# Self-attention phase: reciprocal of the row sums taken in PSUM, projections in other slots, weights loaded at once and split by two engines

## The diff under test

The two sets of transposes, the copy of the sums, the spread of the inverses and their tiles go. VectorE takes the reciprocal of the 128 x 512 sums in the bank itself, 128 columns in each of four slots, and multiplies in the fifth. Projections stand in other slots: K ends one slot earlier; of each group's 16 slots (kt, j), those without a projection were the four with j = 3 and are now (1, 0), (1, 2), (1, 3) and (2, 3). The high half of x is now made by ScalarE, the low half by GpSimd (by VectorE for the first batch). Weights are loaded, without waiting for raw buffers, into the three buffers of the exponentials; ScalarE makes their high halves, VectorE the low ones, K2's after the first slots.

```diff
+WEIGHTS = (Q, K, K2)
+
+LANDED = (16 * (GROUPS + 2), 16 * GROUPS, 16 * (2 * GROUPS + 2))
+
+NORM = TILES + 1
...
-def self_projection(kt, j):
-
-    i = 3 * kt + j + 6
-    return 2 + i // 12, i % 12
+PROJECTED = {(0, 0): (2, 7), (0, 1): (2, 8), (0, 2): (2, 9), (0, 3): (2, 10), (1, 1): (2, 11), (2, 0): (3, 0),
+             (2, 1): (3, 1), (2, 2): (3, 2), (3, 0): (3, 3), (3, 1): (3, 4), (3, 2): (3, 5), (3, 3): (3, 6)}


-        if j < 3:
-            on, i = self_projection(kt, j)
+        if (kt, j) in PROJECTED:
+            on, i = PROJECTED[kt, j]
             if 0 <= g + on < NG:
...
-                pe.wait_ge(s.dve_norm, 2 * d)
+                pe.wait_ge(s.dve_sh, min(d + 2, NG))
+                pe.wait_ge(s.dve_norm, NORM * d)
             for jj in range(PER):
                 done = pe.matmul(sh.bank[6][rows_of(jj), :], sh.ones[:, :], s.added[:, jj, :],
                                  start=True, stop=True, skip_group_check=True)
             done.then_inc(s.pe_tot, 1)
-        if kt == 1 and j == 3 and 0 <= g - 1 < NG:
-            d = g - 1
-            pe.wait_ge(s.act_tot, 2 * d + 1)
-            for k in range(TILES):
-                done = pe.transpose(sh.bank[6][:, tile_of(k)], s.total[:, tile_of(k)], sh.ident[:, :])
-            done.then_inc(s.pe_t1, 1)
-        if kt == 2 and j == 1 and 0 <= g + 1 < NG:
+        if kt == 2 and j == 2 and 0 <= g + 1 < NG:
             d, n16 = g + 1, PER * TILES
             pe.wait_ge(s.dve_max, n16 * (d + 1))
             if g >= 1:
-                pe.wait_ge(s.dve_norm, 2 * (g - 1) + 1)
+                pe.wait_ge(s.dve_norm, NORM * g)
             else:
                 pe.wait_ge(s.dve_k, g + 3)
             pe.transpose(sh.bank[6][0:n16, 0:P], s.negmax[d % 2][:, :], sh.ident[:, :]).then_inc(s.pe_sh, 1)
-        if kt == 2 and j == 3 and 0 <= g - 1 < NG:
-            d = g - 1
-            pe.wait_ge(s.act_tot, 2 * d + 2)
-            pe.wait_ge(s.dve_sh, min(d + 3, NG))
-            for k in range(TILES):
-                done = pe.transpose(sh.bank[6][:, tile_of(k)], s.total[:, tile_of(k)], sh.ident[:, :])
-            done.then_inc(s.pe_t2, 1)
...
+    if g == 0:
+        pe.wait_ge(s.dve_w, GROUPS * WEIGHTS.index(which) + c + 1)
+        if which == Q:
+            pe.wait_ge(s.dve_xt, c + 1)
     if c == 0:
-        if g == 0:
-            pe.wait_ge(s.dve_w, 2 * GROUPS * (which + 1))
         if which == Q:
             if h == 0:
-                pe.wait_ge(s.dve_xt, 2 * GROUPS * (b + 1))
+                if b > 0:
+                    pe.wait_ge(s.pool_xt, GROUPS * b)
             if g > 0:
                 pe.wait_ge(s.act_k2, 2 * g - 1)
         elif which == K2:
             pe.wait_ge(s.dve_q, 2 * g + 2)
-        elif g - 3 >= 1:
-            pe.wait_ge(s.dve_norm, 2 * (g - 3))
...
 def self_scalar(act, s, second, third, sh):
+    for c in range(GROUPS):
+        act.wait_ge(s.raw_landed[c], 16)
+        act.activation(s.xt_hi[0][:, c, :], s.raw[c][:, :], ACT.Copy).then_inc(s.act_xt, 1)
+    for i in range(2 * GROUPS):
+        self_weight_high(act, s, i)
     act.wait_ge(s.dve_bias, 2)
     for n in SELF_SLOTS:
         g, kt, j = split_slot(n)
+        if g == -2 and kt == 0 and j == 2:
+            for i in range(2 * GROUPS, 3 * GROUPS):
+                self_weight_high(act, s, i)
...
-        if kt == 0 and j == 2 and 0 <= g + 2 < NG:
+        if kt == 0 and j == 1 and 0 <= g + 2 < NG:
             d = g + 2
...
-        if kt == 1 and j == 1 and 0 <= g - 1 < NG:
-            act.wait_ge(s.pe_tot, g)
-            if g >= 2:
-                act.wait_ge(s.pe_t2, g - 1)
-            act.activation(s.total[:, :], sh.bank[6][:, :], ACT.Copy).then_inc(s.act_tot, 1)
-        if kt == 1 and j == 2 and 0 <= g - 1 < NG:
-            act.wait_ge(s.pe_pv, TILES * g)
-            if g >= 2:
-                act.wait_ge(s.dve_norm, 2 * (g - 1))
-            act.activation(s.y_raw[:, :], sh.bank[4][:, :], ACT.Copy).then_inc(s.act_raw, 1)
-        if kt == 2 and j == 0 and 0 <= g < NG:
-            act.wait_ge(s.pool_mask, TILES * g + 1)
-            if g >= 1:
-                act.wait_ge(s.pe_tot, g)
-            act.activation(s.added[:, :, 0:P], s.pt[TILES * g % 3][:, :, 0:P], ACT.Copy).then_inc(s.act_copied, 1)
-        if kt == 1 and j == 3 and 0 <= g + 2 < NG:
+        if kt == 1 and j == 2 and 0 <= g + 2 < NG:
             d = g + 2
             ka = s.memory[:, 1, 1:SEQ]
             act.wait_ge(s.pe_k2, d + 1)
             act.activation(ka, sh.bank[7][:, 0:SEQ - 1], ACT.Tanh, bias=bias_column(s, K2, d), scale=KSCALE).then_inc(s.act_k2, 1)
             act.wait_ge(s.act_k2, 2 * d + 1)
             act.activation(ka, ka, ACT.Copy, bias=1.0).then_inc(s.act_k2, 1)
-        if kt == 2 and j == 1 and 0 <= g - 1 < NG:
-            act.wait_ge(s.dve_norm, 2 * (g - 1) + 1)
-            act.activation(s.total[:, :].rearrange("p (a r) -> p a r", r=HEAD_DIM),
-                           s.inverse[:, :].unsqueeze(2).to_broadcast([P, TILES * PER, HEAD_DIM]),
-                           ACT.Copy).then_inc(s.act_tot, 1)
-        if kt == 2 and j == 2 and 0 <= g + 1 < NG:
+        if kt == 1 and j == 2 and 0 <= g - 1 < NG:
+            act.wait_ge(s.pe_pv, TILES * g)
+            if g >= 2:
+                act.wait_ge(s.dve_norm, NORM * (g - 1))
+            act.activation(s.y_raw[:, :], sh.bank[4][:, :], ACT.Copy).then_inc(s.act_raw, 1)
+        if kt == 2 and j == 0 and 0 <= g < NG:
+            act.wait_ge(s.pool_mask, TILES * g + 1)
+            if g >= 1:
+                act.wait_ge(s.pe_tot, g)
+            act.activation(s.added[:, :, 0:P], s.pt[TILES * g % 3][:, :, 0:P], ACT.Copy).then_inc(s.act_copied, 1)
+        if kt == 2 and j == 3 and 0 <= g + 1 < NG:
             d = g + 1
...
+        if kt == 3 and j == 3 and GROUPS <= g + 7 < NG:
+            x = g + 7
+            b, c = divmod(x, GROUPS)
+            act.wait_ge(s.raw_landed[c], 16 * (b + 1))
+            if b >= 2:
+                act.wait_ge(s.pe_k2, GROUPS * (b - 1))
+            act.activation(s.xt_hi[b % 2][:, c, :], s.raw[c][:, :], ACT.Copy).then_inc(s.act_xt, 1)
     arrive(act, sh.self_done)
+
+
+def self_weight(s, i):
+
+    which, c = WEIGHTS[i // GROUPS], i % GROUPS
+    return c, slice(which * DIM, which * DIM + DIM), s.pt[i // GROUPS][:, c, :]
+
+
+def self_weight_high(act, s, i):
+    c, cols, raw = self_weight(s, i)
+    act.wait_ge(s.w_landed[i // GROUPS % 2], LANDED[i // GROUPS])
+    act.activation(s.w_hi[:, c, cols], raw, ACT.Copy).then_inc(s.act_w, 1)
+
+
+def self_weight_low(dve, s, i):
+    c, cols, raw = self_weight(s, i)
+    dve.wait_ge(s.act_w, i + 1)
+    dve.tensor_tensor(s.w_lo[:, c, cols], raw, s.w_hi[:, c, cols].bitcast(F32), ALU.subtract).then_inc(s.dve_w, 1)
...
 def self_vector(dve, s, second, third, cw, sh):
     dve.wait_ge(sh.const, CONSTS)
-    dve.wait_ge(s.bias_landed, 32)
+    for c in range(GROUPS):
+        dve.wait_ge(s.act_xt, c + 1)
+        dve.tensor_tensor(s.xt_lo[0][:, c, :], s.raw[c][:, :], s.xt_hi[0][:, c, :].bitcast(F32),
+                          ALU.subtract).then_inc(s.dve_xt, 1)
+    for i in range(GROUPS):
+        self_weight_low(dve, s, i)
+
+    dve.wait_ge(s.act_w, GROUPS)
     dve.tensor_scalar(s.bias[:, K2 * GROUPS:], s.bias[:, K2 * GROUPS:], KSCALE, None, ALU.mult).then_inc(s.dve_bias, 1)
     dve.tensor_scalar(s.bias_relu[:, :], s.bias[:, Q * GROUPS:(Q + 1) * GROUPS], -RELU, None, ALU.mult,
                       ).then_inc(s.dve_bias, 1)
+    for i in range(GROUPS, 2 * GROUPS):
+        self_weight_low(dve, s, i)
     dve.wait_ge(s.dve_bias, 2)
-    for c in range(GROUPS):
-        self_split_x(dve, s, c)
-    for i in range(3 * GROUPS):
-        which, c = divmod(i, GROUPS)
-        hi, lo = (w[:, c, which * DIM:which * DIM + DIM] for w in (s.w_hi, s.w_lo))
-        dve.wait_ge(s.raw_landed[c], 16 * (which + 2))
-        dve.tensor_copy(hi, s.raw[c][:, :]).then_inc(s.dve_w, 1)
-        dve.wait_ge(s.dve_w, 2 * i + 1)
-        dve.tensor_tensor(lo, s.raw[c][:, :], hi.bitcast(F32), ALU.subtract).then_inc(s.dve_w, 1)
     for n in SELF_SLOTS:
         g, kt, j = split_slot(n)
+        if g == -2 and kt == 0 and j == 3:
+            for i in range(2 * GROUPS, 3 * GROUPS):
+                self_weight_low(dve, s, i)
...
-        if kt == 0 and j == 3 and 0 <= g + 2 < NG:
+        if kt == 0 and j == 2 and 0 <= g + 2 < NG:
...
-        if kt == 2 and j == 0 and 0 <= g - 1 < NG:
+        k = PER * kt + j - PER - 1
+        if 0 <= k < TILES and 0 <= g - 1 < NG:
+            sums = sh.bank[6][:, tile_of(k)]
+            dve.wait_ge(s.pe_tot, g)
+            dve.reciprocal(sums, sums).then_inc(s.dve_norm, 1)
+        if k == TILES and 0 <= g - 1 < NG:
             d = g - 1
-            dve.wait_ge(s.pe_t1, d + 1)
-            if d >= 1:
-                dve.wait_ge(s.act_tot, 2 * d)
-            dve.reciprocal(s.inverse[:, :], sh.bank[6][:, :].rearrange("p (a r) -> p a r", r=HEAD_DIM)[:, :, 0],
```

(62 more changed lines are left out.)

## The program it belongs to

```python
qk = x @ w_attn.T + b_attn
q, k = jnp.split(qk, 2, axis=-1)
q, k, v = (_heads(q), _heads(k), _heads(x))
scores = jnp.einsum('bhqd,bhkd->bhqk', q, k) * scale
scores = jnp.where(causal, scores, -jnp.inf)
y_ar = jnp.einsum('bhqk,bhkd->bhqd', jax.nn.softmax(scores, axis=-1), v)
...
k2 = _heads(x[:, :-1] @ w_k2.T + b_k2)
qa = -jax.nn.leaky_relu(-q2 * scale, negative_slope=0.02)
ka = jax.nn.sigmoid(k2 * scale * 0.02)
```

## The kernel as it stood

| | |
|---|---|
| time, median of 3 runs | 1937.26 us (1931.61 to 1937.35) |
| the profiled execution's own time | 1930.76 us |
| its span | 1928.9 us, 30405 instructions |
| busy: TensorE, VectorE, GpSimd, ScalarE | 1764.2, 1227.2, 1049.0, 979.4 us |
| chain that ended last, by engine | TensorE 70%, VectorE 9%, DMA 5%, GpSimd 4%, ScalarE 4% |
| TensorE busy from 20 to 40 and 40 to 60 us | 16.03 and 12.77 us |
| TensorE busy from 650 to 700 us, where the phase ends | 41.40 us |

### One profiled run, no edit

How to read it: one execution, slowest core, us unless ns; L and a number is a source line. 1 busy time by engine, 2 the same in 40 slices (tenths; PEclk the granted TensorE clock), 3 DMA queues, 4 the chain that set the end, 5 groups by cost and what they waited for, 6 DMA issues and landing times.

```text
span 1928.9 us, 30405 instructions
## 1 busy us (share of the span) xinstructions
PE 1764.2 (91%) x10698; PEld 1119.2 (58%) x10698; DVE 1227.2 (64%) x2723; ACT 979.4 (51%) x1913; POOL 1049.0 (54%) x713
## 2 busy tenths in 40 slices
PE   4899999999999888999988899999999999999886
PEld 3666666666666546877753346464554646455444
DVE  6565665665665536766767576767767676776642
ACT  1455555555555542432445455555655555565543
POOL 1344544444545453644557577666666756666652
PEclk9999999999999979999999999999999999999998
DMA  5545545545545444566625534433343343333100
GB/s 166 146 126 143 159 122 151 152 126 151 147 123 139 129 166 138 170 214 170 187 78 152 132 85 110 115 97 102 94 109 103 103 120 95 104 94 96 59 22 22
DMA packets 166498, 237.24 MB, mean 123 GB/s; under 512 B 21318, under 2 KB 72518, under 8 KB 166348
## 3 DMA queue, kind: packets, MB, share of 16 engines
q1 hardware_dynamic: 166348, 235.31, 44.1%
HBM read 91.57 MB, written 41.94 MB: 69 GB/s over the span
## 4 chain that ended last, share of the span: by engine, by line
PE 70%; DVE 9%; DMA 5%; POOL 4%; ACT 4%; issue 4%; SPq 3%; POOLq 0%; ACTq 0%; DVEq 0%
PE bank L1485 9%; PE bank L163 7%; PE bank L164 5%; PE bank L165 5%; PE bank L1367 5%; PE bank L1434 5%; PE bank L1335 4%; PE bank L1307 4%; PE bank L320 4%; PE bank L253 4%; PE bank L307 3%; POOL cross_added L1777 3%; SPq L628 2%; DVE bank L1625 2%; PE bank L272 2%
## 5 line engine op out<-in xcount | busy, mean ns | idle before, releaser
L1317 DVE TENSOR_REDUCE cross_negmax<-bank 128x1 f32<-128x512 f32 x512 | 342.2, 678 | 210.8 <-PE bank L1307 206.8
L464 DVE CUSTOM_DVE_ANT_0 bank<-bank,future 128x128 f32<-128x128 f32 (+3 forms) x512 | 251.2, 502 | 254.4 <-PE bank L307 251.7
L1554 ACT ACTIVATE cpt<-bank 128x512 f32<-128x512 f32 x512 | 299.8, 595 | 210.7 <-PE bank L1335 207.6
L370 ACT ACTIVATE pt<-bank 128x256 f32<-128x256 f32 (+3 forms) x512 | 218.8, 436 | 281.3 <-PE bank L253 276.4
L1777 POOL TENSOR_TENSOR cross_added<-cross_added,cpt 128x2048 f32<-128x2048 f32 x64 | 292.2, 4566 | 53.5 <-ACT cpt L1554 53.3
L534 POOL TENSOR_SCALAR_AFFINE_SELECT pt<-pt 128x512 f32<-128x512 f32 x128 | 81.2, 635 | 376.9 <-ACT pt L370 376.8
L1307 PE MATMUL bank<-cqk 96*128 96x512 f32 x512 | 260.6, 513 | 22.4 <-DVE cross_negmax L1317 12.0
L1335 PE MATMUL bank<-cqk 98*128 98x512 f32 x512 | 228.5, 447 | 27.4 <-ACT cpt L1554 18.8
L1777 POOL TENSOR_TENSOR cross_added<-cpt,cpt 128x2048 f32<-128x2048 f32 x32 | 146.4, 4576 | 183.5 <-ACT cpt L1554 183.5
L163 PE MATMUL bank<-xt_hi,w_hi 128*128 128x512 f32 x384 | 168.5, 439 | 26.2 <-DVE w_lo L451 16.8
L253 PE MATMUL bank<-qk 98*128 98x256 f32 (+2 forms) x512 | 180.7, 356 | 8.1 <-DMA qk<-self_shift 6.7
(11 more groups left out here) (176 smaller groups left out, 3501.1 us busy)
## 6 DMA issues: line engine op xcount, KB each, us to landing
qk<-stage SPq DMA_DIRECT2D x384, 128.0 KB, 2.4
cqk<-cstage SPq DMA_DIRECT2D x384, 128.0 KB, 2.4
scratch_memory<-memory SPq DMA_DIRECT2D x32, 512.0 KB, 3.8
ma<-scratch_memory SPq DMA_DIRECT2D x32, 512.0 KB, 3.9
raw<-in_x_t SPq DMA_DIRECT2D x32, 256.0 KB, 3.0
v<-in_x SPq DMA_DIRECT2D x32, 256.0 KB, 3.2
scratch_y_ar<-y_ar SPq DMA_DIRECT2D x32, 256.0 KB, 2.4
my_ar<-scratch_y_ar SPq DMA_DIRECT2D x32, 256.0 KB, 4.6
```

The lines of the kernel that those rows point to most:

```text
L464: dve.tensor_tensor_reduce(out=scores, in0=scores, in1=sh.future[:, SEQ - P * (qt + 1):SEQ], scale=-1.0, scalar=-NEG, op0=ALU.add, op1=ALU ...
L1317: dve.reduce_max(s.negmax[gm % 2][:, col:col + 1], max_bank(sh, m)[:, :], AX, negate=True).then_inc(s.dve_max, 1)
L1554: act.activation(s.pt[step % 3][:, j, :], sh.bank[2 + n % 2][:, :], ACT.Exp, scale=SCALE_CROSS).then_inc(s.act_exp, 1)
```

## Forecast, written ahead of the run

TensorE was taken to bound the self-attention phase. From 1937 us, 60 removed from TensorE, 32 of stalls added and 6 off the start gave about 1903 us, range 1874 to 1930.

## Measured

Faster: a run takes 1.8% less time than it did.

The changed kernel takes 1900.87 us (median of 4 runs, 1898.91 to 1902.05) against 1935.42 us for the kernel before in the same comparison: a ratio of 0.9823, with a 95% interval of 0.9803 to 0.9843, or 34.6 us less. The profiled execution's span fell from 1928.9 to 1898.0 us, by 30.9 us.

What follows compares the result with a forecast made beforehand.

Steps and rivals of the forecast that it cites:

- TensorE bounds the phase, so its time counts: Middle of self-attention: TensorE busy 192.1 of 200 us, VectorE 124; matmul time removed counts unless another engine becomes slower.
- Removed, 40.5 us of transposes: Self-attention groups: two transpose sets of the row sums leave TensorE, 19.7 and 20.8 us busy time in 32 groups.
- The wait of the sum matmul goes: Self-attention groups: key projection ends one slot earlier, so most of the sum matmul's 17.7 us wait should go.
- VectorE's four reciprocals fit: Each self-attention group: reciprocals add 3.8 us, the x split leaves; VectorE's total still fits about 20 us.
- The reciprocals and ScalarE's passes together stall TensorE about 1 us per group: Consecutive slots, two without projection: reciprocals and ScalarE's passes before the next exponential stall TensorE, 32 us in all.
- 6 us at the start: Before the first projection matmul: loads issued at once and weight split shared by two engines take 6 us off.
- The way to a slower kernel: Late product holds TensorE at the maxima's transpose over 3 us per group; near 1967 us; chance of slower 0.12.
- The net forecast for the steady groups: Self-attention groups: about 60 us removed from TensorE, less 32 us of new stalls.

Runs made afterwards that it cites:

- new start: Kernel before, with weights loaded at once into the exponentials' buffers and split by two engines: 1926.53 against 1928.97 us, ratio 0.9989.

## Looking back

### Why the prediction came out near the time

The change made the kernel 34.6 us faster (1900.87 against 1935.42 us; 1903 was forecast), and 30.9 us between the two profiled executions. The main cause is in the self-attention phase: one group of heads takes 19.80 us instead of 20.48, over 28 periods 19.0 us, as TensorE no longer makes eight transposes per group and the projections stand in other slots, where the sum matmul's wait for the key is gone. The period is read from the matmul of the row sums, made once per group. The first of these comes at 74.6 instead of 83.2 us. The table says what each part earned up to the last one's start, in two orders of adding the parts to the new start, the split of x going with the first of them:

| step | 28 steady periods | ahead of and behind them | at the last row sum |
|---|---|---|---|
| new start | -0.9 us | 4.8 us | 3.9 us |
| projections in other slots, added first | 5.9 us | 7.6 us | 13.5 us |
| reciprocal in PSUM for the transposes, second | 14.1 us | -4.2 us | 9.9 us |
| reciprocal in PSUM for the transposes, added first | 10.9 us | -3.9 us | 7.0 us |
| projections in other slots, second | 9.1 us | 7.3 us | 16.4 us |

The last column comes from the start of the last row sum: 706.81 us before, 702.94 with the new start alone, 689.49 with all but the reciprocals, 695.95 with all but the slots, 679.59 with all; either order adds up to 27.2 us. In the 28 periods, where the granted clock is 1.00 in all these kernels, the reciprocals in place of the transposes earn more than the slots in either order. At the edges of the phase it is the other way round, but in its last three groups the clock differs: they take 46.0 us at 0.89 with all but the reciprocals, 50.5 us at 0.73 with all, and 53.9 us at 0.72 with all but the slots. How much of this is the clock and how much is TensorE's wait for VectorE there was not separated.

By the times, each of the two parts is worth 12 to 13 us when added first and 19 to 20 us when added second, give or take about 6 us by the ratios' intervals, so the times do not rank them. The split of x is worth under 1 us at the last row sum: back on VectorE it moved that start by 0.8 us and no period.

- **TensorE bounds the phase, so its time counts.** This held, though the pace of a group is also set by short waits for ScalarE and VectorE between matmuls.
- **Removed, 40.5 us of transposes.** This term was mis-sized: it took the busy time of the two groups, 19.7 + 20.8 us. Matmuls overlap in the trace; from start to start the eight transposes put the next matmuls off by 0.36 + 0.45 us in one group, and 0.81 x 32 = 26 us. Even that came back in part: put back into the changed kernel, they cost 0.50 us per group. The Trainium skill, in Perfetto Trace Analysis, section "Identifying the Most-Contended Engine", says that matmul busy share is not a good measure of how close one is to the roofline, because pipelined instructions look smaller in the trace. This trace agrees that busy time misleads, but for these transposes the other way: their bars, 1.23 us per group, look larger than the 0.81 us for which they held the queue.
- **The wait of the sum matmul goes.** It did: 17.7 us of idle time in the kernel before, none after. The forecast left out the second wait that the slots relieve, for ScalarE's tanh in the bank of the query projection. It took 0.55 us per group, the idle time of the first wait; from start to start the two delayed TensorE by 0.72 + 0.49 = 1.21 us in one group.
- **VectorE's four reciprocals fit.** Right in the steady groups: cut to an eighth of their columns, they left the period at 19.80 us. The split that VectorE gave up was worth a little more than assumed: the high half of x took it 0.90 us on average in the kernel before, not the 0.69 us of the low half. In the last groups they do not fit: there the transpose of the maxima waits up to 1.9 us for the product, a wait that is gone with the short ones.
- **The reciprocals and ScalarE's passes together stall TensorE about 1 us per group.** The size held, 0.16 + 0.23 + 0.73 = 1.12 us in one group, and of the mechanism ScalarE's part: with the copy of y moved behind the next exponential, the period fell from 19.80 to 19.47 us, while the short reciprocals moved nothing. But the stall was charged to the removal of the transposes; most of it replaces the 1.21 us of old waits, and the same wait for the exponential, 12.8 us from 100 to 600 us, stands in the kernel that keeps the transposes (14.0 us in the changed one).
- **6 us at the start.** The first row sum came 8.7 us earlier. With the new start alone it was 5.4 us, of which 3.9 were left at the last row sum, and the time was 0.9989 of before, with an interval of 0.9968 to 1.0009.
- **The way to a slower kernel: the product finishes so late that the transpose of the maxima holds TensorE.** In the steady groups it did not: in one of them VectorE's product ended at 359.95 us, and the transpose followed its predecessors without a gap at 360.88.

So the time was met with errors that cancel, and that it came within 3 us is luck: too much for the transposes (40.5 for 26 us), too little for the old waits (0.55 for 1.21 us per group) and for the start. The net forecast for the steady groups, 60 - 32 = 28 us, stands against 19.0 us measured; the start's 2.7 us more and 3.7 us behind the phase's last row sum make up most of the rest. Nor do the corrected terms close: 0.81 + 1.21 - 1.12 = 0.90 us per group, from one group of each kernel, where 0.68 was measured. Where the 3.7 us come from was not tried: from the last row sum to the end the profiled executions of all kernels timed here take between 1211 and 1224 us, with the same code there.

### What to carry to other kernels

Size a removed matmul by the distance from its start to the next one's start, less what its predecessor needs, and not by its busy time; then take even that as an upper bound until a run has shown it, as here 0.81 us per group became 0.50. When work is taken from the bounding engine, list every short wait it has in that stretch and ask which engine frees each one: without the new slots, part of the saved queue time turned into a longer wait for ScalarE (15.3 instead of 6.1 us from 100 to 600 us). Of two parts that meet in such waits, time each with the other present and absent: here each earned more when the other was there, and the rescheduling, which looked like a detail, was worth about as much in time as the removed instructions. And compare stretches at the same granted clock: the steady groups and the end of the phase rank the two parts in opposite order.

### What the runs showed that was not expected

A pass behind which the next exponential must wait can be costly even on an engine that is half idle: ScalarE is busy 113 of 200 us, yet moving one 0.58 us copy behind the exponential shortened each group by about a third of a microsecond (19.80 to 19.47 us). VectorE, in contrast, went from 141 to 156 us busy in 200 when both halves of x came back to it, and the period stayed at 19.80 us.
